# Half as many pows a tile, spread low products and a single clip in a recurrence with attention

## What was changed

The second clip into `q1_copy` goes; the single clip takes its lower bound from a PSUM tile that holds it in all columns, and the square of the first stage goes to SBUF. The sixteen low products of stage 3 are spread, four a stage, from stage 2 on, with two buffers. Ten products instead of twelve stand ahead of the first half's gather, and the sum of what was issued comes last. The heads' pows are taken 16 columns at a time in stage 1, instead of 8 in stages 2 and 3; the scalings move from stages 0 and 1 to stages 2 and 3. In slots with a sum of heads, two VectorE sums move to the end of the stage.

```diff
-        SQ_AT, SUMSQ_AT, MEAN_AT, RMS_AT, TURN_AT, ROW_AT = [2, 2, 3, 3], [4, 5, 5, 5], 6, 7, 7, [9, 10]
+        SQ_AT, SUMSQ_AT, MEAN_AT, RMS_AT, TURN_AT, ROW_AT = [2, 2, 3, 3], [4, 5, 5, 5], 6, 9, 7, [9, 10]
-        HEAD_SQ_AT, HEAD_SUM_AT, HEAD_ROOT_AT, HEAD_NORM_AT = [20, 21, 28, 29], [21, 22, 29, 30], [22, 23, 30, 31], [24, 25, 32, 33]
-        QT_AT, KT_AT, QT_COPY_AT, KT_COPY_AT = [27, 27, 28, 28], [34, 34, 35, 35], 29, 36
-        LASTS = V_ADD_AT[1] + 1
+        HEAD_SQ_AT, HEAD_SUM_AT, HEAD_ROOT_AT, HEAD_NORM_AT = [20, 21, 28, 29], [21, 22, 29, 30], [25, 33], [26, 27, 34, 35]
+        QT_AT, KT_AT, QT_COPY_AT, KT_COPY_AT = [29, 29, 30, 30], [36, 36, 37, 37], 31, 38
+        LASTS = KT_COPY_AT + 1
...
-                if n % STAGES == MOVED_STAGE and n > STAGES:
-                    products(coup_lo, tanh_moved, range(C), range(C), after=(moved_ready, n // STAGES)).then_inc(moved_used, 1)
+                t, k = divmod(n - MOVED_FROM, STAGES)
+                if t >= 1:
+                    mm = products(coup_lo, tanh_moved[t % 2], [k], range(C), after=(moved_ready, t))
+                    if k == C - 1:
+                        mm.then_inc(moved_used, 1)
                 products(coup_hi, tanh_delta, first, first, after=(delta_ready, 2 * n + 1))
-                products(coup_hi, tanh_delta, first, second, after=(delta_ready, 2 * n + 2))
-                products(coup_hi, tanh_delta, second, first).then_inc(coupled, 1)
-                sum_issued(tanh_delta)
+                products(coup_hi, tanh_delta, first, second[:1])
+                products(coup_hi, tanh_delta, second, first, after=(delta_ready, 2 * n + 2)).then_inc(coupled, 1)
+                products(coup_hi, tanh_delta, first, second[1:])
                 products(coup_hi, tanh_delta, second, second).then_inc(coupled, 1)
+                sum_issued(tanh_delta).then_inc(issued_summed, 1)
...
-            def clip_q(t, to=None):
-                dst, done = (q1, q1_ready) if to is None else to
-                dve.tensor_scalar(dst[:, :], stage_out[STAGES - 1][:, :], q_limit[:, 0:1], q_limit[:, 1:2], ALU.min,
-                                  ALU.max)._wait_ge(input_ready, 2 * STAGES * t + 2).then_inc(done, 1)
+            def clip_q(t):
+                dve.wait_ge(floor_ready, 1)
+                stt(q1[:, :], stage_out[STAGES - 1][:, :], q_limit[:, 0:1], q_floor, ALU.min,
+                    ALU.max)._wait_ge(input_ready, 2 * STAGES * t + 2).then_inc(q1_ready, 1)
...
 # stage 0 of VectorE
                     clip_q(t)
-                    clip_q(t, (q1_copy, q1_copied))
...
 # stage 1 of VectorE
-                if t:
+                heads = sums_heads(n)
+                if t and not heads:
                     add_x1(t - 1)
...
+                find_known(n)
                 add_to_p(t, 0)
-                find_known(n)
                 add_to(base[:, 2, :], q1[:, :], GAIN[2][0], pd_part[:, 2, :]).then_inc(base2_step, 1)
+                if t and heads:
+                    add_x1(t - 1)
...
-                    for j in (j for j in range(4) if HEAD_ROOT_AT[j] == i):
-                        heads_of = HEADS // 2
-                        head_roots(4 * tile + j, j * heads_of, heads_of, 1)
+                    for part in (part for part in range(2) if HEAD_ROOT_AT[part] == i):
+                        head_roots(4 * tile + 2 * part, part * HEADS, HEADS, 2)
```

More of the change, by code:

```diff
@@ L127, in fhn_attention_program @@
         base = ps_own_use[:, 3:3 + STAGES, :]
+        q_floor = ps_own_use[:, 3 + STAGES, :]
         def ps_chunk(chunk):
@@ L183, in fhn_attention_program @@
         tanh_first = sb("tanh_first", [P, C, B], F16)
-        tanh_moved = sb("tanh_moved", [P, C, B], F16)
+        tanh_moved = [sb(f"tanh_moved{k}", [P, C, B], F16) for k in range(2)]
         tanh_delta = sb("tanh_delta", [P, C, B], F16)
@@ L192, in fhn_attention_program @@
         own = sb("own", [P, CB])
-        q1_copy = sb("q1_copy", [P, CB])
+        q1_sq = sb("q1_sq", [P, CB])
         base0 = sb("base0", [P, CB])
@@ L263, in fhn_attention_program @@
             sem(n) for n in ("input_ready", "tanh_f32_ready", "tanh_first_ready", "delta_ready", "coupled"))
-        moved_ready, moved_used, ident_16_ready = (sem(n) for n in ("moved_ready", "moved_used", "ident_16_ready"))
+        issued_summed, moved_ready, moved_used, ident_16_ready = (
+            sem(n) for n in ("issued_summed", "moved_ready", "moved_used", "ident_16_ready"))
         sq_ready, own_ready, base_ready, known_ready = (
@@ L269, in fhn_attention_program @@
         x_scaled_ready, drive_ready, pd_ready = (sem(n) for n in ("x_scaled_ready", "drive_ready", "pd_ready"))
-        base2_step, base3_step, q1_copied = sem("base2_step"), sem("base3_step"), sem("q1_copied")
+        base2_step, base3_step, floor_ready = sem("base2_step"), sem("base3_step"), sem("floor_ready")
         x1_ready, x1_sq_ready, x1_sq_summed, sumsq_ready, mean_ready, rms_col_ready = (
@@ L334, in one_in_two @@
             return a.rearrange("p (h e d) -> p h e d", e=2, d=D)[:, :, e, :]
-        SQ_AT, SUMSQ_AT, MEAN_AT, RMS_AT, TURN_AT, ROW_AT = [2, 2, 3, 3], [4, 5, 5, 5], 6, 7, 7, [9, 10]
+        SQ_AT, SUMSQ_AT, MEAN_AT, RMS_AT, TURN_AT, ROW_AT = [2, 2, 3, 3], [4, 5, 5, 5], 6, 9, 7, [9, 10]
         XG_AT, HI_AT, LO_AT = [2, 3, 4, 4], [3, 5, 5, 6], [5, 6, 7, 7]
-        QKV_AT, PRODUCT_HALVES, SHIFT_HALVES, MOVED_STAGE = 8, [3, 3, 2, 3], [4, 4, 2, 4], 3
+        QKV_AT, PRODUCT_HALVES, SHIFT_HALVES, MOVED_FROM = 8, [3, 3, 2, 3], [4, 4, 2, 4], 2
         PRODUCTS = 3 * C
@@ L530, in sum_issued @@
                 def sum_issued(x, anew=False):
-                    pe.matmul(ps_issued, ident_16[:, :], x[:, :, :].rearrange("p c b -> p (c b)"), start=anew, stop=True, skip_group_check=True)
+                    return pe.matmul(ps_issued, ident_16[:, :], x[:, :, :].rearrange("p c b -> p (c b)"), start=anew, stop=True, skip_group_check=True)
                 if n == 0:
@@ L782, in _ @@
                 tanh(n)
-                act.activation(ps_sq, stage_in(n)[:, :], ACT.Square, scale=to_sq[s]).then_inc(sq_ready, 1)
+                act.activation(ps_sq if s else q1_sq[:, :], stage_in(n)[:, :], ACT.Square, scale=to_sq[s]).then_inc(sq_ready, 1)
                 if s == 0:
@@ L890, in background, with sums_heads @@
                         sum_heads(tile, j)
+            def sums_heads(slot):
+                return any(i in HEAD_SUM_AT for tile, i in at(slot))
             def norm_heads(part):
@@ L1019, in tanh_change @@
                 else:
+                    if h == 0:
+                        dve.wait_ge(issued_summed, n)
                     issued = by_chunk(ps_issued[:, half])
@@ L1048, in stage0 @@
                     dve.tensor_copy(tanh_first[:, :, :].rearrange("p c b -> p (c b)"), tanh_of(0)[:, :]).then_inc(tanh_first_ready, 1)
+                    dve.wait_ge(scalars_ready, 6)
+                    dve.tensor_copy(q_floor, q_limit[:, 1:2].to_broadcast([P, CB])).then_inc(floor_ready, 1)
                 background(n)
@@ L1053, in stage0 @@
                 add_to(base0[:, :], q1[:, :], GAIN[0][0], pd_part[:, 0, :])._wait_ge(pd_ready, 2 * t + 1).then_inc(base_ready, 1)
[L1054 to L1057, removed]
+                stt(own0[:, :], q1_sq[:, :], sq_limit[:, 0:1], q1[:, :], ALU.min, ALU.mult)._wait_ge(sq_ready, n + 1).then_inc(own_ready, 1)
                 dve.wait_ge(base_ready, n + 1)
@@ L1070, in stage1 @@
                 add_to(base[:, 1, :], q1[:, :], GAIN[1][0], pd_part[:, 1, :])._wait_ge(pd_ready, 2 * t + 2).then_inc(base_ready, 1)
+                find_known(n)
                 add_to_p(t, 0)
-                find_known(n)
                 add_to(base[:, 2, :], q1[:, :], GAIN[2][0], pd_part[:, 2, :]).then_inc(base2_step, 1)
+                if t and heads:
+                    add_x1(t - 1)
             def stage2(t):
                 n = STAGES * t + 2
+                heads = sums_heads(n)
                 dve.wait_ge(input_ready, 2 * n)
                 add_to(base[:, 2, :], stage_out[0][:, :], GAIN[2][1], base[:, 2, :])._wait_ge(base2_step, t + 1).then_inc(base_ready, 1)
-                add_to_p(t, 1)
+                if not heads:
+                    add_to_p(t, 1)
                 background(n)
@@ L1087, in stage2 @@
                 add_to(base[:, 3, :], stage_out[0][:, :], GAIN[3][1], base[:, 3, :])._wait_ge(base3_step, 2 * t + 1).then_inc(base3_step, 1)
+                if heads:
+                    add_to_p(t, 1)
             def stage3(t):
@@ L1135, in find_scale @@
                 dve.tensor_scalar(q1[:, :], flat, scale[:, 0:1], 1.0 / STEP_IN[0], ALU.mult, ALU.mult).then_inc(q1_ready, 1)
-                dve.tensor_scalar(q1_copy[:, :], flat, scale[:, 0:1], 1.0 / STEP_IN[0], ALU.mult, ALU.mult).then_inc(q1_copied, 1)
                 dve.wait_ge(cols_in, 48)
@@ L1242, in find_moved @@
                 pool.wait_ge(tanh_f32_ready, 2 * STAGES * t + 2)
-                if t >= 2:
```

(7 more changed lines are left out.)

## The computation

```python
# a FitzHugh-Nagumo network, 64 steps of Runge-Kutta over 512 cells
def _derivative(q, p, drive, coupling, bias):
    i_couple = jnp.tanh(q) @ coupling.T
    dq = q - q ** 3 / 3.0 - p + drive + i_couple + bias
    dp = EPSILON * (q + ALPHA - BETA * p)
    return (dq, dp)
# four derivatives a step (q + 0.5*DT*dq1, q + 0.5*DT*dq2, q + DT*dq3)
q_next = jnp.clip(q + DT / 6.0 * (dq1 + 2 * dq2 + 2 * dq3 + dq4), -CLAMP, CLAMP)
p_next = jnp.clip(p + DT / 6.0 * (dp1 + 2 * dp2 + 2 * dp3 + dp4), -CLAMP, CLAMP)
...
x = x + network(cond, cond, drive=x)          # (128, 64, 512)
# conditioned attention, 16 heads of 32
xn = _rms_norm(x, g_norm) * (1.0 + scale) + shift
q, k, v = split(xn @ W_qkv)
q, k = _rms_norm(q, g_q), _rms_norm(k, g_k)   # by head
o = softmax(q @ k.T * d ** -0.5) @ v
x = x + o + o @ W_out
```

## Baseline

| what | value |
|---|---|
| time, median of 3 (lowest to highest) | 541.85 us (541.23 to 549.95) |
| profiled execution's own time | 541.62 us |
| its span, slowest core | 539.7 us |
| PE, VectorE, ScalarE, GpSimd busy | 86%, 88%, 50%, 57% |
| chain that ended last: VectorE, PE, issue | 45%, 36%, 11% |
| gathers of the first half, starts in one step | 250.08, 251.89, 253.66, 255.03, 256.54 us |
| GpSimd: scaled input and drive, one step | 0.45 and 0.29 us |
| GpSimd: shift addition to a part of QK, gain of two chunks | 0.73, 0.77 us |

### One profiled run, no edit

How to read it: one execution, slowest core, us unless ns; L and a number is a source line. 1 busy time by engine, 2 the same in 40 slices (tenths; PEclk the granted TensorE clock), 3 DMA queues, 4 the chain that set the end, 5 groups by cost and what they waited for, 6 DMA issues and landing times.

```text
span 539.7 us, 21751 instructions; the slowest of 8 cores (537.6 to 539.7 us)
## 1 busy us (share of the span) xinstructions
PE 462.9 (86%) x6605; PEld 347.5 (64%) x6605; DVE 476.1 (88%) x2664; ACT 271.2 (50%) x1338; POOL 307.6 (57%) x592
## 2 busy tenths in 40 slices
PE   0497999989898989888989899889988999689995
PEld 0487668666666666666666666666666667457774
DVE  2799998999999999999999999999999997599971
ACT  0455554446644554465446545644464444366651
POOL 1557754467547854776477757753775475414333
PEclk9999999555555555565555555555555556899999
DMA  8950000000100010001000100020002001332451
GB/s 219 313 176 3 2 4 2 22 3 3 50 15 1 4 44 20 2 4 48 16 3 3 48 16 2 4 61 4 3 3 60 4 4 40 105 125 83 141 177 60
DMA packets 10596, 25.56 MB, mean 47 GB/s; under 512 B 1904, under 2 KB 1904, under 8 KB 10096
## 3 DMA queue, kind: packets, MB, share of 16 engines
q1 hardware_dynamic: 10480, 24.16, 14.5%
HBM read 15.77 MB, written 8.39 MB: 45 GB/s over the span
## 4 chain that ended last, share of the span: by engine, by line
DVE 45%; PE 36%; issue 11%; ACT 3%; POOL 2%; DMA 1%; DVEq 1%; POOLq 0%; SPq 0%; ACTq 0%
PE psum L524 14%; DVE stage_out L980 9%; PE psum L512 9%; DVE psum L1000 8%; DVE tanh_delta L1021 7%; PE psum L627 4%; DVE psum L986 4%; DVE known L1032 3%; DVE known L1059 2%; DVE psum L1057 2%; PE psum L584 2%; DVE base L1000 2%; ACT tanh_f L770 2%; PE psum L460 2%; DVE head_sum L878 2%
## 5 line engine op out<-in xcount | busy, mean ns | idle before, releaser
L524 PEld LDWEIGHTS psum<-tanh_delta,coup_hi 128*128 128x128 f16 x4096 | 144.3, 106 | 125.2 <-DVE tanh_delta L1021 124.4
L524 PE MATMUL psum<-tanh_delta,coup_hi 128*128 128x16 f16 x4096 | 166.3, 177 | 42.0 <-DVE tanh_delta L1021 33.2
L770 ACT ACTIVATE tanh_f<-stage_out 128x32 f32<-128x32 f32 x384 | 68.1, 222 | 152.5 <-DVE stage_out L980 151.8
L980 DVE TENSOR_TENSOR stage_out<-psum,known 128x32 f32<-128x32 f32 x512 | 78.6, 188 | 9.2 <-PE psum L524 1.7
L1238 POOL TENSOR_TENSOR pd_part<-drive,p_state 128x64 f32<-128x64 f32 x64 | 20.5, 320 | 94.5 <-DVE p_state L1037 94.3
L1000 DVE SCALAR_TENSOR_TENSOR psum<-stage_out,psum 128x64 f32<-128x64 f32 x384 | 73.5, 221 | 0.9 <-issue 0.7
L512 PE MATMUL psum<-wqkv_hi,xg_hi 128*128 128x512 f32 (+1 forms) x129 | 71.8, 620 | 0.0
L512 PE MATMUL psum<-wqkv_lo,xg_hi 128*128 128x512 f32 (+1 forms) x143 | 70.6, 568 | 0.0
L512 PE MATMUL psum<-wqkv_hi,xg_lo 128*128 128x512 f32 (+1 forms) x143 | 70.0, 566 | 0.0
L1021 DVE TENSOR_TENSOR tanh_delta<-tanh_f,psum 128x32 f16<-128x32 f32 x384 | 58.6, 186 | 2.4 <-ACT tanh_f L770 1.0
L1251 POOL TENSOR_TENSOR pd_part<-p_part,drive 128x192 f32<-128x192 f32 x64 | 37.7, 590 | 32.4 <-ACT p_part L756 31.8
(11 more groups left out here) (150 smaller groups left out, 923.1 us busy)
## 6 DMA issues: line engine op xcount, KB each, us to landing
v_scratch<-v_row SPq DMA_DIRECT2D x16, 256.0 KB, 2.9
x_all<-v_scratch SPq DMA_DIRECT2D x8, 512.0 KB, 4.1
wqkv_f<-w_qkv SPq DMA_DIRECT2D x1, 3072.0 KB, 22.8
x_all<-x_T SPq DMA_DIRECT2D x4, 512.0 KB, 23.9
wemb_f<-w_emb SPq DMA_DIRECT2D x1, 2048.0 KB, 13.1
x_scratch<-x_row SPq DMA_DIRECT2D x8, 256.0 KB, 2.8
x_in<-x_scratch SPq DMA_DIRECT2D x8, 256.0 KB, 4.5
out<-wemb_f SPq DMA_DIRECT2D x8, 256.0 KB, 4.0
```

What stands on the lines that cost most here:

```text
L524: mm = pe.matmul(ps_chunk(chunk), w[:, k, chunk * P:(chunk + 1) * P], x[:, k, :], start=(anew and k == 0 and chunk % 2 == 0), stop=(k == C ...
L770: act.activation(tanh_of(n)[:, half], stage_in(n)[:, half], ACT.Tanh, scale=to_q[s]).then_inc(tanh_f32_ready, 1)
L980: dve.tensor_tensor(stage_out[n % STAGES][:, half], ps_couple[h], known[n % 2][:, half], ALU.add)._wait_ge(coupled, 2 * n + h + 1).then_in ...
```

## Measured

The edit cost 0.64% of the run time.

The changed kernel takes 544.96 us (median of 4 runs, 544.59 to 545.21) beside 541.64 us before: a ratio of 1.0064, with a 95% interval of 1.0049 to 1.008. One of the four runs before took 549.95 us, a slow run, and the ratio leaves it out. The changed kernel is 0.6% slower, by a little but clearly.

The account below looks back on a forecast made before the run. The prediction took one serial chain of 256 stages to bound the kernel. Its terms, -13 - 7.8 - 6 + 3 + 22.5 + 3, gave about +2 us, shaded to 540 us, no change; range 525 to 552 us.

Parts of the forecast that it names:

- The chain of 256 stages: Whole kernel: one serial chain through ScalarE, VectorE and TensorE bounds it, four stages take about 6.4 us; only savings there count.
- The drive addition comes some 1.9 us late: GpSimd's queue from the second stage to the next step's drive addition: late in 13 steps, 25 us.
- Two readings: Read from the profile before: a 16-column pow takes 3.1 us; VectorE waits 0.54 us at worst for the drive addition.
- the old schedule costs 2.5 us: VectorE's wait for GpSimd's drive addition before the change: 2.5 us lost, set against the 25 us.
- the end grows by 3 us: After the steps: the last pow falls behind them and holds up the last tile by about 3 us.
- the whole term: GpSimd's pow schedule: 22.5 us for the late drive addition plus 3 us at the last tile.
- The second clip is worth 13 us: First stage on VectorE: removing this clip saves about 0.2 us a step, 13 us over 63 steps.
- its stretched cases: First stage on VectorE: some second clips take 0.7 us instead of 0.31 us; removing them saves 7.8 us in sum.
- Ten products and spread low products: TensorE: low products four a stage in idle time, ten products instead of twelve; saves 0.1 us a step, 6 us.
- VectorE's order costs 3 us: Second stage on VectorE: the known part ahead of the sum of p costs perhaps 0.05 us, 3 us.
- The step that failed: Last step: from a sum of about +2 us to 540 us, no change, since some GpSimd work may slip into gaps.

## Review

### Why the prediction was right on the stall and wrong on the sign

The main cause of the outcome: **the new schedule of the heads' pows costs more than the single clip saves.** One pow (the power of -1/2 that normalises the heads) of 16 columns takes 2.93 us on GpSimd, in the second stage. The scalings that follow it were put into the third and fourth stage, ahead of the addition of drive and p for the next step (the drive addition) and of the next tile's gain, and VectorE and ScalarE stop for these. With the pows, their scalings, the turns (transposes) and the tile's own root put back to their old places, and all else changed, the kernel took 524.61 us instead of 544.96: the schedule costs 20.35 us. In the kernel before, the schedule alone cost 15.6 us (557.61 beside 542.02); there VectorE waited 10.3 us for the drive addition instead of 13.4 us.

Point by point:

- *The chain of 256 stages bounds the kernel, and GpSimd is a side engine that can stop it.* Right. GpSimd became less busy (307.6 to 299.0 us) while its share of the chain that ended last rose from 2% to 15%.
- *The drive addition comes some 1.9 us late in 13 steps, 25 us.* Right in mechanism and size. In the 13 steps behind a pow the first stage takes 3.50 and 3.30 us, where other steps have about 1.6 us: some 1.8 us each, 23 us. It was not all the drive addition: VectorE's first sum waited 13.4 us for it, and 9.4 us came by another way that the prediction had not seen. In the step behind the second pow ScalarE waits for the gain of the next tile, which stands behind a scaling on GpSimd, and its tanh comes late. Two readings were off: the pow takes 2.93 us in the steps, not 3.1, and the longest earlier wait for the drive addition was 0.8 us, not 0.54.
- *Against this the old schedule costs 2.5 us, and the end grows by 3 us.* The old schedule costs more once the single clip is in: beside the kernel with the old schedule and all else changed, the 13 steps behind a new pow are 24.6 us longer in sum and those behind an old pow 5.6 us shorter. The end grew by 2.0 us (90.0 to 92.0); with the schedule alone in the kernel before it did not grow (90.2 us), and why is not shown. So the whole term was forecast at 25.5 us and measured at 20.35.
- *The second clip is worth 13 us, and its stretched cases 7.8 us more.* Right in kind, some 4.5 us too much (20.8 forecast): the single clip alone took the kernel from 541.82 to 525.55 us, 16.3 us. When the first stage shortens, the old pows already make the drive addition late more often (4.4 us of waits in that run, 2.5 us before).
- *Ten products and spread low products give 6 us, VectorE's order costs 3 us.* Together they gave next to nothing: with the old pows, the whole change took 524.61 us and the clip alone 525.55 us. With VectorE's old order alone put back the changed kernel took 542.75 us instead of 544.96, so the order costs 2.2 us, near the forecast; some 3 us are then left for the products, a difference and not measured alone. The fourth stage gained (median 1.51 to 1.44 us) and the second lost about as much (1.59 to 1.67 us): the known part (the summand of a gather that does not come from TensorE) now stands right behind the base sum that it needs, and waits for it to finish, where one sum ran in between before. VectorE's idle time ahead of it rose from 0.4 to 7.1 us.
- *The step that failed is the last one.* The terms summed to +2 us, 543.6 us, and that was then shaded by nearly 4 us to 540 "since some GpSimd work may slip into gaps". There were no gaps to slip into: from the pow to the drive addition GpSimd idled 0.15 us in all, in each of the 13 steps. The shading moved the forecast to the other side of no change, where the kernel became 3.3 us slower (544.96 beside 541.64). That the sum itself came out so near was luck: the clip was forecast some 4.5 us too high, products and order together some 2 us, the pows some 5 us, and these cancelled. The measured terms, -16.3 for the clip, -0.9 for products and order and +20.35 for the pows, add up to the total because each is the step from one run to the next, and do not check it.

How much of the stall is the pow itself, and how much the place of what follows? With the pows kept and only the scalings and turns two slots later, the kernel took 534.0 us: 11.0 us came back, and 14.7 us in the steps alone, since the end became 4 us longer. Of the 19.2 us by which the steps differ between the changed kernel and the one with the old schedule (429.8 and 410.6 us from first gather to last), moving the scalings takes away three quarters and leaves 4.5 us. Pow and scalings stand in one queue, so the shares hold for this order of taking them out; the other order was not tried. Passing the drive addition ahead of the same work gave back 5.2 us only: the scaling and the shift addition then held ScalarE's squares, and the next tanh, one stage later. Here a priority for one reader on a full queue mostly changed who waits. What the 16-column pow costs against two of 8 columns at the same place was not tried.

### What to carry to other kernels

Ahead of merging or moving side work, add up the side engine's queue from the moved piece to the next piece that the chain reads, and compare it with the time that the chain leaves; here a merge that saved 0.4 us went with a schedule that put 1.8 us of followers (two scalings and a shift addition) between the pow's work and a reader. Look at all readers of that queue: one stall went through VectorE and one through ScalarE, and moving one reader ahead shifted the wait to another. If the queue has no gaps there, don't discount the sum for gaps.

### What the runs showed of the hardware that was not expected

In the kernel before, the VectorE clip from SBUF to SBUF is stretched beside GpSimd's work. The timeline before has both a clip that was and one that was not:

```profile
275.52 1.66 POOL L1262 TENSOR_TENSOR head_rms<-head_eps,minus_half 128x8 f32<-128x8 f32 x1 [0.21 <-POOL head_eps L1258]
...
276.46 0.31 DVE L986 TENSOR_SCALAR q_copy<-stage_out,q_limit 128x64 f32<-128x64 f32 x1
...
290.58 0.68 DVE L986 TENSOR_SCALAR q_copy<-stage_out,q_limit 128x64 f32<-128x64 f32 x1
...
290.60 0.61 POOL L1269 TENSOR_TENSOR qk_row<-qk_row,head_rms 128x256 f32<-128x256 f32 x1
```

The clip at 290.58 ends at 291.26, 0.05 us after GpSimd's scaling (291.21). In the trace 23 of 63 such clips took over 0.45 us, and each of them ended 49 to 52 ns after an operation of GpSimd. The clip that writes PSUM took 347 to 349 ns in all 64 cases. The Trainium skill, "SBUF — State Buffer", section "Who interferes with whom", states that VectorE in a 2-port mode (which `tensor_scalar` can enter) and GpSimd take a shared pair of SBUF ports as a lock, and that the other "fully blocks". These clips agree. That section of the Trainium skill has the pair held for the whole instruction; the clip at 276.46 took 0.31 us in the middle of a pow of 1.66 us, as did two others inside a pow, so for a pow the trace shows otherwise.

A pow costs by its columns: 1.66 us for 8 and 2.93 us for 16, so 1.27 us for 8 more. Merging two of 8 into one of 16 saves 0.39 us and one small addition (0.25 us), not half.

The granted clock of TensorE made no difference that the spans show. In the profiled execution after:

```profile
core 0: 542.9 us, clock 0.994
...
core 4: 543.1 us, clock 0.661
```

Core 0 was granted nearly the upper level (2.4 GHz) throughout, core 4 a mean of both levels, with the lower one (1.2 GHz) in 26 of the 40 slices of its span, most of the steps; with the same instructions they differ by 0.2 us in span. From 150 to 400 us, where core 4 had the lower level, its products of 128x128 by 16 columns started 27 ns apart in the median, as on core 0.
